# Scatter stage of a graph network: seven of 27 tiles summed per source on TensorE, and a reordered node phase

**Profile.** One profiled execution on the slowest core, in us unless ns is written; L12 is line 12 of the kernel. 1 busy time (PEld: TensorE's weight loads), 2 busy tenths in 40 slices (PEclk: granted clock), 3 DMA queues, 4 the chain that ended last, 5 costly groups with the idle time before them and its releaser, 6 DMA issues. The chain is left out here.

```text
span 7023.0 us, 153375 instructions
## 1 busy us (share of the span) xinstructions
PE 4787.8 (68%) x58704; PEld 4063.1 (58%) x58704; DVE 5188.1 (74%) x10261; ACT 2625.4 (37%) x1616; POOL 4902.4 (70%) x4182
## 2 busy tenths in 40 slices
PE   5121112111159997899969998899969997588895
PEld 5121112111147776677757776677757776588884
DVE  8555555555159997899969997899969997666663
ACT  0122222211015554355535554455535554233231
POOL 4588888888617776677757776677757775277773
PEclk9555555555569999899979998899979997688875
DMA  5566666666413333233323333233323332122230
GB/s 236 100 102 105 93 93 102 104 94 94 62 37 111 121 121 105 78 119 111 121 62 121 120 119 98 86 111 121 119 64 121 119 111 93 33 77 76 77 80 26
DMA packets 439125, 691.07 MB, mean 98 GB/s; under 512 B 215328, under 2 KB 320828, under 8 KB 418008
## 3 DMA queue, kind: packets, MB, share of 16 engines
q0 software_dynamic: 231696, 178.11, 16.9%
q1 hardware_dynamic: 180948, 214.85, 11.6%
q10 hardware_dynamic: 26382, 296.81, 10.7%
HBM read 298.07 MB, written 391.20 MB: 98 GB/s over the span
## 5 line engine op out<-in xcount | busy, mean ns | idle before, releaser
L232 POOL DMA_INDIRECT sage_edges_got<-h_rows,all_index x2550 | 2633.7, 1033 | 1095.5 <-issue 1084.8
L282 PE MATMUL sage_edges_ps_feat<-sage_edges_hots,all_parts 125*64 125x320 bf16 x45000 | 3123.7, 300 | 141.8 <-DVE sage_edges_hots L254 141.3
L282 PEld LDWEIGHTS sage_edges_ps_feat<-sage_edges_hots,all_parts 125*64 125x64 bf16 x45000 | 2530.8, 110 | 711.9 <-DVE sage_edges_hots L254 192.0
L254 DVE TENSOR_SCALAR sage_edges_hots<-all_picked_src,all_node_id 125x1280 bf16<-125x1280 f16 x3750 | 1886.9, 566 | 132.3 <-PE sage_edges_ps_feat L282 71.4
L929 POOL DMA_INDIRECT table<-scatter_sums,scatter_to_row x810 | 1371.6, 1693 | 312.2 <-issue 191.9
L232 POOL DMA_INDIRECT last_edges_got<-h_rows,all_index x630 | 609.5, 967 | 325.8 <-issue 325.8
L883 PE MATMUL scatter_ps_pick<-all_curv_part,scatter_turned_hot 125*128 125x25 bf16 x2430 | 70.1, 182 | 1030.2 <-DVE scatter_turned_hot L782 1030.2
L1138 ACT ACTIVATE sage_edges_both<-sage_run_max 128x1728 f32<-128x1728 f32 x150 | 497.8, 3319 | 675.7 <-DVE sage_run_max L1170 662.6
L1141 ACT ACTIVATE sage_edges_both<-sage_run_sum 128x1728 f32<-128x1728 f32 x150 | 495.6, 3304 | 495.7 <-DVE sage_run_sum L1170 495.7
L883 PEld LDWEIGHTS scatter_ps_pick<-all_curv_part,scatter_turned_hot 125*128 125x128 bf16 x2430 | 67.1, 104 | 1035.8 <-DVE scatter_turned_hot L782 1035.8
L1170 DVE TENSOR_TENSOR_SCAN sage_run_sum<-sage_edges_mask_sum,sage_edges_ps_work 128x1792 f32<-128x1792 bf16 x150 | 582.9, 3886 | 5.1
(11 more groups left out here) (311 smaller groups left out, 4888.6 us busy)
## 6 DMA issues: line engine op xcount, KB each, us to landing
scan_rows<-sage_edges_both ACTq DMA_DIRECT2D x150, 1728.0 KB
all_picked_src<-by_tile SPq DMA_DIRECT2D x180, 320.0 KB
sage_edges_got<-h_rows,all_index POOLq DMA_INDIRECT x2550
first_rows<-prep_zero SPq DMA_DIRECT2D x30, 877.5 KB
scatter_filled<-first_rows SPq DMA_DIRECT2D x30, 877.5 KB, 16.3
scatter_tile_src<-by_tile SPq DMA_DIRECT2D x30, 864.0 KB
scatter_rows<-in_edge SPq DMA_DIRECT2D x30, 864.0 KB, 10.0
sum_rows<-last_edges_both ACTq DMA_DIRECT2D x30, 864.0 KB
```

Of the source, the lines that this page charges most:

```text
L232: pool.indirect_dma_start(got[:, k, i, :], None, rows, bass.IndirectOffsetOnAxis(ap=index[:, k, i:i + 1], axis=0)).then_inc(self.gathered[ ...
L254: nc.vector.tensor_scalar(hots[:, (k * NA + a) % RING, :], tile_src[0:NB, k, PICKED - self.xt:PICKED, :].rearrange("b t e -> b (t e)"), no ...
L282: ins = nc.tensor.matmul(ps_feat[side * D:(side + 1) * D, q, 0:SPAN], parts[:, a, s, :], hots[:, (k * NA + a) % RING, at:at + SPAN], start ...
```

**Starting point.**

- profiled execution: 7024.85 us, span 7023.0 us, mean granted clock 0.813
- busy share of the span: PE 68%, DVE 74%, ACT 37%, POOL 70%
- a chunk of the scatter stage: PE products for it start at 1007.43 and 1061.71 us
- POOL scatters of that stage: 810, mean 1693 ns, busy 1371.6 us
- PE products of the layers: 45000, busy 3123.7 us

**Computes.**

```python
# block 0: gated messages, summed by SOURCE (row), with counts
cdiff = jnp.abs(curvature[row] - curvature[col])[:, None]
gate = jax.nn.sigmoid(cdiff * W_curv[:, 0] + b_curv)
msg = x[col] * gate
mean = segment_sum(msg, row) / jnp.maximum(cnt, 1.0)
out = gelu(mean @ W_lin.T + b_lin)
# block 1: edge_attr (64 wide) summed by SOURCE, mean, two-layer MLP
# block 2: 5 times: x[src] gathered, max and mean by DESTINATION,
#          concat @ wl.T + bl + x @ wr.T, layer norm, + residual, silu; then an MLP
# block 3: relu(x[src] + edge_attr @ W_edge + b) summed by DESTINATION, MLP, batch norm
```

**Change tried.** Of each chunk's 27 tiles the first 20 are scattered as before, now to five tables. The other seven are summed straight into the node they belong to: their rows are split into three bf16 parts (ScalarE and VectorE), VectorE makes for each tile a one-hot row of 3072 node columns, in a ring of two buffers, and TensorE multiplies the 128x128 parts with it in 18 products of 512 columns that stay open in six PSUM banks over all 30 chunks. The last 53 nodes and the counts have products of their own in the two other banks, which they share with the lookup of curvatures and the sums of scattered tiles; ScalarE copies them out and VectorE adds them up in SBUF. ScalarE also copies the looked-up curvatures out, one scattered tile at a time is summed and copied (before, three), and at the end the six banks are copied, transposed by node and stored as one more table. Steps of VectorE and TensorE are interleaved in another order for this.

In the layers and the last block the copy of the lifted features is in two halves with a signal each. In the layers' node phase ScalarE copies the carried values out of PSUM, the products with the node's own features go into the accumulator ahead of the aggregated ones, the first bf16 part of the new features comes from a second Silu on ScalarE instead of a VectorE copy, the centring takes two VectorE operations instead of three, and the end rows are gathered for 128 partitions instead of 125. Some semaphores are merged. Cut to its core:

```diff
-NT = 6
+NT = 5
+SUMMED = 7
+SENT = TC - SUMMED
+FULL = 6
+REST = N - FULL * 512
+HOTS = 2
...
+        def product(a, s, q, side):
+            at = (side * 2 + q) * SPAN
+            return nc.tensor.matmul(ps_feat[side * D:(side + 1) * D, q, 0:SPAN], parts[:, a, s, :],
+                                    hots[:, (k * NA + a) % RING, at:at + SPAN],
+                                    start=(a == 0 and s == 0), stop=(a == NA - 1 and s == 2))
+
+        for a in range(NA - 1):
             pe.wait_ge(self.hot_made, c * NA + (a + 1))
             for s in range(3):
                 for q in range(2):
                     for side in range(2):
-                        at = (side * 2 + q) * SPAN
-                        ins = nc.tensor.matmul(ps_feat[side * D:(side + 1) * D, q, 0:SPAN], parts[:, a, s, :],
-                                               hots[:, (k * NA + a) % RING, at:at + SPAN],
-                                               start=(a == 0 and s == 0), stop=(a == NA - 1 and s == 2))
+                        ins = product(a, s, q, side)
             ins.then_inc(self.hot_used, 1)
+        pe.wait_ge(self.hot_made, c * NA + NA)
+        for q in range(2):
+            for s in range(3):
+                for side in range(2):
+                    ins = product(NA - 1, s, q, side)
+            ins.then_inc((self.first_lifted, self.hot_used)[q], 1)
 
     def hold_lifted(self, dve, nc, ps_feat, feat, c):
+        dve.wait_ge(self.first_lifted, c + 1)
+        nc.vector.tensor_copy(feat[:, 0, :], ps_feat[:, 0, 0:SPAN]).then_inc(self.first_held, 1)
         dve.wait_ge(self.hot_used, c * NA + (NA + RING))
-        nc.vector.tensor_copy(feat[:], ps_feat[:, :, 0:SPAN]).then_inc(self.picked, 1)
+        nc.vector.tensor_copy(feat[:, 1, :], ps_feat[:, 1, 0:SPAN]).then_inc(self.picked, 1)
 
     def stand(self, pe, nc, feat, ps_rows, ident, c):
 
-        pe.wait_ge(self.picked, c + 3)
+        pe.wait_ge(self.first_held, c + 1)
         pe.wait_ge(self.stood_read, c + 1)
         flat = feat[:].rearrange("p q e -> p (q e)")
         for j in range(HALVED):
+            if j == SPAN // P:
+                pe.wait_ge(self.picked, c + 3)
             ins = nc.tensor.transpose(ps_rows[:, j * P:(j + 1) * P], flat[:, j * P:(j + 1) * P], ident[:])
         ins.then_inc(self.stood, 1)
...
+                        high, middle = row_parts[:, k, :, 0, :], row_parts[:, k, :, 1, :]
+                        act.wait_ge(gated_first, i + 1)
+                        act.wait_ge(edge_loaded[k], q * 16 + 16)
+                        act.wait_ge(extra_added, i * 2 + 2)
+                        nc.scalar.activation(high, rows[:, k, SENT:TC, 0:2 * D], ACT.Copy).then_inc(split_held, 1)
+                        act.wait_ge(split_made, i * 2 + 1)
+                        nc.scalar.activation(middle, rows[:, k, SENT:TC, 0:2 * D], ACT.Copy).then_inc(split_held, 1)
+                        act.wait_ge(extra_used, i + 1)
+                        if not last:
+                            hold_picked(i + 1)
+                        nc.scalar.activation(rest_now[:], ps_rest, ACT.Copy).then_inc(extra_held, 1)
+                        nc.scalar.activation(counts_now[:], ps_count, ACT.Copy).then_inc(extra_held, 1)
                         act.wait_ge(sent[k], q + 1)
-                        for j in range(NG):
-                            act.wait_ge(summed, i * NG + (j + 1))
-                            nc.scalar.activation(sums[:, k, j * GR:(j + 1) * GR, :].rearrange("p t f -> p (t f)"),
-                                                 ps_sum[:, j % 3, 0:GR * RW], ACT.Copy).then_inc(sums_held, 1)
+                        for j in range(SENT):
+                            act.wait_ge(summed, i * SENT + (j + 1))
+                            nc.scalar.activation(sums[:, k, j, :], ps_mixed[:, j % 2, BESIDE:BESIDE + RW],
+                                                 ACT.Copy).then_inc(sums_held, 1)
...
+                    def node_hot(c, k, i):
+
+                        dve.wait_ge(sum_hot_used, c * SUMMED + (i + 1))
+                        v.tensor_scalar(sum_hots[:, (k * SUMMED + i) % HOTS, :], col_id[:, 0:FULL * 512],
+                                        src_c[:, bass.ds(c * TC + (SENT + i), 1)], None,
+                                        ALU.is_equal).then_inc(sum_hot_made, 1)
+
...
+                    def leave_rest(c, k):
+
+                        dve.wait_ge(split_held, c * 2 + 1)
+                        for t0, n in pieces(SUMMED, GR):
+                            at = rows[:, k, SENT + t0:SENT + t0 + n, 0:2 * D]
+                            ins = v.tensor_tensor(at, at, row_parts[:, k, t0:t0 + n, 0, :], ALU.subtract)
+                        ins.then_inc(split_made, 1)
+
+                    def low_part(c, k):
+
+                        dve.wait_ge(split_held, c * 2 + 2)
+                        for t0, n in pieces(SUMMED, GR):
+                            ins = v.tensor_tensor(row_parts[:, k, t0:t0 + n, 2, :],
+                                                  rows[:, k, SENT + t0:SENT + t0 + n, 0:2 * D],
+                                                  row_parts[:, k, t0:t0 + n, 1, :], ALU.subtract)
+                        ins.then_inc(split_made, 1)
+
...
+                    def step(i, k, q, link, first=False, last=False):
                         index_rows(i, k, q, link)
+                        fill_lines(i, link)
+                        if not first:
+                            node_hot(i - 1, 1 - k, 3)
                         gate_arguments(i, k, link)
+                        if not first:
+                            node_hot(i - 1, 1 - k, 4)
                         if not last:
-                            find(i + 1, link)
+                            find(i + 1, 1 - k, link, first)
+                        if not first:
+                            node_hot(i - 1, 1 - k, 5)
+                        if not last:
                             compare(i + 1, 1 - k)
+                        if not first:
+                            node_hot(i - 1, 1 - k, 6)
                         gated(i, k)
+                        extra_hots(i, first)
+                        leave_rest(i, k)
+                        node_hot(i, k, 0)
+                        low_part(i, k)
                         if not last:
-                            count(i + 1, 1 - k, link)
-
-                    find(0, link)
+                            count(i + 1, 1 - k, 0, SENT // 2)
+                        node_hot(i, k, 1)
+                        if not last:
+                            link(count(i + 1, 1 - k, SENT // 2, SENT))
+                        dve.wait_ge(rows_made, i + 1)
+                        node_hot(i, k, 2)
+                        add_extra(i)
+                        if not last:
+                            curvature(i + 1, 1 - k, link)
...
+                    def extras(c, k):
+
+                        pe.wait_ge(extra_made, c * 2 + 2)
+                        for i in range(SUMMED):
+                            nc.tensor.matmul(ps_count, hot_hi[:, i, :], hot_lo[:, k, SENT + i, :], start=(i == 0),
+                                             stop=(i == SUMMED - 1))
+                        pe.wait_ge(split_made, c * 2 + 2)
+                        for i in range(SUMMED):
+                            for s in range(3):
+                                ins = nc.tensor.matmul(ps_rest, row_parts[:, k, i, s, :], rest_hot[:, i, :],
+                                                       start=(i == 0 and s == 0), stop=(i == SUMMED - 1 and s == 2))
+                        ins.then_inc(extra_used, 1)
+
+                    def node_products(c, k, first, last):
+
+                        for at in range(first, last):
+                            i, s, p = at // (3 * FULL), at // FULL % 3, at % FULL
+                            if s == p == 0:
+                                pe.wait_ge(sum_hot_made, c * SUMMED + (i + 1))
+                            ins = nc.tensor.matmul(ps_node[:, p, :], row_parts[:, k, i, s, :],
+                                                   sum_hots[:, (k * SUMMED + i) % HOTS, p * 512:(p + 1) * 512],
+                                                   start=False, stop=False, skip_group_check=True)
+                            if s == 2 and p == FULL - 1:
+                                ins.then_inc(sum_hot_used, 1)
+
+                    def add_up(c, k, q, first, last):
 
                         pe.wait_ge(same_made, c + 2)
                         pe.wait_ge(rows_made, c + 1)
                         pe.wait_ge(edge_loaded[k], q * 16 + 16)
-                        for j in range(NG):
-                            if not first:
-                                pe.wait_ge(sums_held, c * NG + (j - 2))
-                            elif j >= 3:
-                                pe.wait_ge(sums_held, j - 2)
-                            for i in range(GR):
```

(129 more changed lines are left out.)

348 lines of the change are left out of this document (217 added, 131 removed).

**Estimate beforehand.** GpSimd paced the scatter stage; afterwards three engines near 40 us and a two-buffer ring would give 44 us chunks. Savings of 300 - 30 + 45 + 30 = 345 us gave 6670 us, between 6570 and 6820.

**Outcome.** Run time went down by 4.2%.

The kernel after takes 6725.25 us (median of four runs, 6719.59 to 6726.91), before 7017.58 us in the same runs: ratio 0.9582, 95% interval 0.9565 to 0.9599, 292 us less. The profiled executions have spans of 7023.0 and 6722.0 us, 301 us apart.

| stage | before, us | after, us | difference |
|---|---|---|---|
| up to the first row indices | 253.0 | 246.6 | -6.4 |
| first to last row indices (29 chunks) | 1547.3 | 1364.0 | -183.3 |
| from there to the next stage's loads | 104.2 | 86.2 | -18.0 |
| first node stage | 171.0 | 170.9 | -0.2 |
| five layers | 3906.0 | 3820.0 | -86.0 |

What follows compares the result with a forecast made beforehand.

Steps and rivals of the forecast that it cites:

- GpSimd's 20 scatters at 1.99 us each, 40 us per chunk: Scatter stage: 20 scatters of 1.69 us with 0.3 us between them need 40 us of GpSimd per chunk, before 54.
- A chunk of 44 us, held by three engines near 40 and the ring of two buffers: Scatter stage: GpSimd, VectorE and TensorE near 40 us, tied by two one-hot buffers, clock not always full: 44 us per chunk.
- The guess that TensorE's clock would rise but not be full: Scatter stage: TensorE's granted clock, 0.59 before, would not be full all the time; part of the 44 us per chunk.
- The saving of 10 us per chunk, 300 us in all: Scatter stage: a chunk falls from 54 to 44 us, 30 times, saving 300 us.
- 30 us for the epilogue: End of scatter stage: six bank copies, 25 transposes and one store give back about 30 us.
- 45 us from the copy in two halves: Layers: a 0.43 us wait and half the 0.82 us copy leave TensorE's path, about 0.3 us in 150 chunks.
- 30 us from the node phases: Five layers' node phases: early self products and one conversion moved to ScalarE save about 6 us each.
- Slower by a clock that stays low, near 7270 us: Scatter stage: at the lower clock 126 products take 57 us, a chunk about 64; kernel near 7270 us; slower: 0.05.

**Why the prediction was right in direction and size, and where its steps missed.**

**The main cause.** Seven of 27 scatters per chunk were taken from GpSimd, which set the pace of the scatter stage before and still does. With only that removal, in the kernel before and without any of the sums that replace the seven tiles, the kernel took 6676.3 us for 7019.9 us, 344 us less. The work that replaces them gives back about 136 us of it, and the layers add 86 us. The kernel took 6725.25 us for 7017.58, 292 us less. The forecast was 6670 us, 345 less, in a range of 6570 to 6820. Its mechanism, fewer scatters on the engine that sets the pace, is what happened. That the total came so near is partly luck: too much was promised for the chunks and the copy, too much was set aside for the epilogue, and too little was promised for the node phases.

**GpSimd's 20 scatters at 1.99 us each, 40 us per chunk.** This step failed. It took the mean scatter's price, 1.69 us and 0.3 us between two, as fixed. Even by the removal alone a chunk took 42.4 us. The mean scatter took 1.754 us (1.3 us per chunk), in part because about one in each chunk takes 3.8 us while VectorE gates the messages, however many others there are; and with five tables in place of six GpSimd waited for tables (1.1 us per chunk). In the kernel after, VectorE makes the one-hots of the last 53 nodes and of the counts and subtracts the first rests right behind the gating. The solid block grows from 3.8 us to 6.5 us (7.5 with the one-hot row ahead of it) and the held scatter from 3.8 to 8.7 us; the mean scatter is 2.051 us, and 20 x (2.051 + 0.30) = 47.0 us. With the gating operations and the duplicate counts interleaved, the same work in another order, the 8.7 us scatters went and the kernel took 6649.1 us, 76 us less.

The Trainium skill, in "SBUF — State Buffer", section "Who interferes with whom", says that a VectorE instruction with two SBUF inputs contends with a GpSimd instruction that reads SBUF; its section "Summary: rules for kernel authors" says that the second one to issue blocks until the first finishes. The trace agrees in part: a scatter that started 1.5 us into the gating of the kernel before, whose operations all have two SBUF inputs, was held. But it was held until the whole run of them had ended, not one. That a scatter counts as an instruction that reads SBUF is not shown by a run.

Two more rows do not fit a rule of two inputs alone. Beside the gate's arguments, 27 operations of 64 columns that also have two SBUF inputs, scatters took 1.56 to 1.66 us. And a one-hot row, with one tensor as input, right behind the block could prolong the hold: with the block's operations reading a factor of one from SBUF, the scatter ended 1.43 us behind that row. What divides the cases was not found. It is not the kind of instruction (with tensor_tensor written as scalar_tensor_tensor the scatter still took 8.68 us), and it is not a scalar operand from SBUF (with it in the block too, 8.01 us).

**A chunk of 44 us, held by three engines near 40 and the ring of two buffers.** The period was 47.0 us and for another reason: with 14 of 18 node products of each tile left out, TensorE's busy share fell from 82% to 46% and the chunk only to 46.5 us. The work of the other two engines was sized well: TensorE was busy for 38.5 us of a chunk (35 forecast) and VectorE for 37.7 us (40 forecast). The guess that TensorE's clock would rise but not be full was right as well: 0.88, for 0.56 in the chunks before. The ring of two one-hot buffers was not what held the chunk: in the kernel after, VectorE waited 58 us in 1300 us for a buffer and 143 us for GpSimd. With the interleaved order it waited 93 us in 1200 us for a buffer and 14 us for GpSimd, and the chunk took 44.8 us. But GpSimd, too, waited 2.3 us more per chunk there, mostly for a table, so whether the ring or the tables set that period is open. It is near the forecast 44 us by chance, as it took another order of work to come there. The saving of 10 us per chunk, 300 us in all, turned out as 6.3 us per chunk, 183 us over the 29 chunks.

**30 us for the epilogue.** It cost nothing that shows. The node sums were stored at 1681.6 us, while GpSimd issued its last scatter at 1689.1 us and the next stage loaded the first table 7.7 us later, as before (7.8 us); the gap from the last row indices to the next stage fell from 104.2 to 86.2 us. This error and the one above partly cancel: 270 us were forecast for the stage, 208 measured.

**45 us from the copy in two halves.** Mis-sized: the edge phase of the first layer went from 709.6 to 704.1 us, so about 27 us in five if the others did the same; that is 0.18 us per chunk for the forecast 0.3. The mechanism is there: in 30 chunks of a layer TensorE waited 28.8 us for the copy before and 6.6 us after, and VectorE 17.5 us for TensorE before and 2.4 us after. But a part turned into another wait. From the waits of VectorE in a layer's edge phase, before and after:

```profile
DVE sage_edges_ps_work L1169 <- ACT sage_edges_ps_work L1132: 9.5, 12, 5.6
```

```profile
DVE sage_edges_ps_work L1381 <- ACT sage_edges_ps_work L1344: 21.4, 19, 3.4
```

VectorE, now earlier, waits for ScalarE to lay out the gathered rows, and ScalarE waits for GpSimd's gathers as long as it did before (37.8 us in this stretch before, 36.1 us after).

**30 us from the node phases.** Too small: the first layer's node phase fell from 72.9 to 62.3 us, 53 us in five at that rate. The forecast left out that the end rows are gathered for 128 partitions instead of 125. A gather then takes 0.945 us, not 1.199; 25 x 0.254 = 6.4 us per phase. With the gathers of the five layers and of the last block put back to 125 partitions the kernel took 6747.8 us, 22.6 us more, so more than a third of the node phases' gain is this. How the rest divides between the earlier self products, the ScalarE conversion and the shorter centring was not tried.

**Slower by a clock that stays low, near 7270 us.** It did not happen: with TensorE busy for 82% of the chunks the granted clock was 0.88. With most of the node products left out, and TensorE busy for 46%, it was 0.62.

**What to carry to other kernels.**

When GpSimd's indirect DMAs set the pace, price them in the neighbourhood that they will have, not in the old one: work added to an engine with slack can make each of them longer, and here a scatter held beside a solid run of VectorE operations, nearly all with two SBUF inputs, cost 7 us per chunk. Interleaving them with others took 4.5 us off the scatters, of which 2.2 us reached the kernel's time. Count the removed instructions and the fixed losses of a period apart; only the first scale. And after a wait is taken away, look for the engine that is next, as behind the two-part copy.

**What the runs showed of the hardware.**

- A scatter that takes 1.56 us alone took 8.69 us when it started beside a one-hot row (one input, 3072 columns) that a 6.5 us run of operations with two SBUF inputs followed, and 3.8 us when it started 1.5 us into a 3.8 us run. In both cases it ended 1.43 to 1.44 us behind the run. Where it starts counts: in the kernel before, scatters that had started 0.38 us ahead of the gating, with no one-hot row there, or 0.40 and 0.79 us into it took 1.56 to 1.57 us, and in the last chunk one that started 1.58 us into it took 1.62 us.
- A one-hot row has one tensor as input, and with the factor from SBUF the hold lasted until 1.43 us behind such a row (8.01 us). How much of the 8.69 us is the row's ahead of the block was not tried.
- The kind of instruction (tensor_tensor or scalar_tensor_tensor) and a scalar from SBUF did not free the scatter: 8.69, 8.68 and 8.01 us, and 2.051, 2.040 and 2.052 us in the mean.
- An indirect gather of 128 partitions was cheaper for GpSimd than one of 125: 0.945 us for 1.20 us.
